# An 11x11 after a 31x31 depthwise convolution with group norms: normalisations divided between two engines, and statistics put ahead of x_hi

## The chip, the cores and the metric

The kernel runs on all 8 cores of one Trainium2 chip. The 192 channels are split into 24 per core, so the cores do the same work on other channels and exchange nothing. The metric is device time in microseconds of the slowest core. A core has TensorE (PE, with its weight loads PEld), VectorE (DVE), ScalarE (ACT), GpSimd (POOL) and SyncE (SP, which here only issues DMAs). Each engine runs its own instructions strictly in the order in which they are written, and waits at semaphores for the others.

## The reference

```
x = x + conv31x31(gn(x), weight) + bias      # depthwise, 192 channels, 56x56, batch 32
x = x + conv11x11(gn(x), kernels)            # depthwise, kernels built from 4 points

def gn(v):      # 32 groups of 6 channels, per image
    m, s = mean, var over (6 channels, 56, 56)
    return (v - m) / sqrt(s + 1e-5)
```

A core holds 4 groups of 6 channels. The second norm needs the statistics of the first convolution's result over all six channels of a group.

## The kernel before

Work is cut into 48 **jobs**, one per channel and convolution: 24 of the 31x31 convolution (FIRST, "31x31 jobs") and 24 of the 11x11 (SECOND). `order_of_jobs` writes them out by hand: jobs 0 to 8 are 31x31, then the two kinds alternate (jobs 9, 11, ..., 35 are 11x11, jobs 10, 12, ..., 34 and 36 are 31x31), 37 is the last 31x31 job, and 38 to 47 are 11x11. An image is held in four bands of 16 rows (32 images x 4 bands = 128 partitions) in `raw`, where the residual is added in place.

A job n goes through these steps, each on a fixed engine:

- ACT `normalise(n)`: raw -> images (L745).
- DVE `transpose_in(n)`: images -> xt (L1046).
- POOL `differences(n)`: column differences in xt (L705, L707, L709, L710 for a 31x31 job; L712 for an 11x11 job).
- ACT `high_inner`, `high_outer` (L761, L771): x_hi, the rounded part of xt; DVE `low_inner`, `low_outer` (L1056, L1061): x_lo, the rest.
- PE: stage 0 needs low_inner, the following stages need low_outer.
- ACT `copy_middle` (L782 to L788), DVE `combine`, `outputs`, `transpose_out` (L1068, L1076 to L1081, L1087): the result back into image layout, `yt`.
- `add_residual(n)`: yt added to raw, on POOL (L719) up to job 37, on DVE afterwards; it raises the semaphore `residual_added`.
- ACT `statistics2(n)` for a 31x31 job (L853 to L858): mean and squared deviation of the sum that add_residual has just written, for the second norm.

Everything before PE is made AHEAD = 2 jobs ahead: while PE is in job n, ACT makes x_hi of job n+2. An 11x11 job amid 31x31 jobs is transposed one job earlier still (`transposed_early`), so in the alternating part POOL's order of work for a pair of jobs is: differences(n+2), add_residual(n-1), differences(n+3), add_residual(n). For jobs 20 and 21: differences(22), add(19), differences(23), add(20), then differences(24). In the same part ACT goes, in job 21: copy_middle(21), normalise(24), x_hi of 23, statistics2(20).

x_hi and x_lo have three places (`place`): 31x31 jobs take turns with two, and 11x11 jobs amid them share one, so high_inner(23) waits until PE has done job 21.

A normalisation turns the six channels' statistics into a scale and a shift. For (FIRST, g) they come from DVE's `statistics1` (batch-norm statistics of x, two per channel, L1034, at the jobs of MEASURED_AT), for (SECOND, g) from statistics2. In `SPREAD` they are divided: ACT gathers the parts, DVE aggregates (`moments`), ACT makes the square root (`deviation`), DVE the reciprocal (`inverse`), ACT the rest (`write_norm`). Before the change (FIRST, 0), (FIRST, 1) and (SECOND, 0) are not in SPREAD: DVE makes them in one piece (`normalisation`, L974 to L1001) with ACT giving the root. They fall into jobs 3 (FIRST, 1) and 6 (SECOND, 0); the others into jobs 12, 16, 24, 28 and 39.

The wait that matters below is in statistics2:

```python
def statistics2(n):
    g, c = JOBS[n][1:]
    act.wait_ge(residual_added, n + 1)
```

## Time and profile before

| | us |
|---|---|
| median of 3 runs (range) | 499.6 (499.28 to 501.22) |
| the profiled execution, device time | 499.43 |
| its span on the slowest core (core 7) | 497.9 |
| PE busy | 426.7 (86%) |
| DVE busy | 389.8 (78%) |
| POOL busy | 330.2 (66%) |
| ACT busy | 281.2 (56%) |

The rows further down are of core 7. A timeline row gives start, duration, engine, line of the kernel, operation, tiles and shapes, and in brackets the idle time of the engine ahead of it and what ended that idle time. "L853 <- POOL raw L719" means that line 853 waited for what line 719 wrote.

### The profile page before, as it was taken

The page shows a single profiled execution, that of the slowest core. Times are in us where ns is not written, and L with a number is a line of the kernel's source. Part 1 is how long each engine was busy: PE and PEld are TensorE (multiplying, and loading weights), DVE is VectorE, ACT ScalarE, POOL GpSimd, SP SyncE. Part 2 cuts the span into 40 slices and gives each one's busy share as a digit, 9 for nine tenths or more (in the row PEclk, how much of TensorE's full clock was granted, in tenths as well). Part 3 has the DMA queues.
Part 4 walks back from the last instruction along what each step waited for, and adds up shares of the span by engine and source line. Part 5 has one row for each costly group of instructions (what it writes and reads, how often), then busy time and mean ns, then how long its engine had stood idle before and what let it go on. Part 6 is the DMA issues. An engine that isn't in the chain of part 4 may idle for free.

```text
span 497.9 us, 9295 instructions; the slowest of 8 cores (496.1 to 497.9 us)
## 1 busy us (share of the span) xinstructions
PE 426.7 (86%) x3096; PEld 404.0 (81%) x3096; DVE 389.8 (78%) x459; ACT 281.2 (56%) x472; POOL 330.2 (66%) x211
## 2 busy tenths in 40 slices
PE   0089999697979999899999998899999999777994
PEld 0079999597969998799989997899998998655773
DVE  5765557768766898897898998897888757688996
ACT  6251542447554947747756467567674644885441
POOL 9674485177718686698779777779779793513330
PEclk9999999998997999899999999899999999899998
DMA  7598979999999999598999899699869930172522
GB/s 193 141 193 187 215 191 180 205 176 189 199 206 205 229 185 196 104 253 213 184 182 193 257 218 203 109 255 201 149 124 264 200 55 1 27 199 65 169 113 111
DMA packets 123779, 86.35 MB, mean 173 GB/s; under 512 B 68324, under 2 KB 120676, under 8 KB 122068
## 3 DMA queue, kind: packets, MB, share of 16 engines
q1 hardware_dynamic: 123304, 85.74, 83.5%
q8 instruction: 25, 0.41, 0.4%
q14 instruction: 22, 0.18, 0.1%
q10 hardware_dynamic: 428, 0.02, 0.1%
HBM read 73.34 MB, written 12.40 MB: 172 GB/s over the span
## 4 chain that ended last, share of the span: by engine, by line
issue 26%; DVE 24%; POOL 23%; ACT 13%; PE 10%; DMA 2%; DVEq 1%; SPq 0%; ACTq 0%; POOLq 0%
PE acc L1262 10%; POOL xt L705 7%; DVE xt L1046 6%; POOL xt L709 5%; DVE acc L1076 5%; POOL xt L712 4%; POOL xt L710 4%; ACT x_hi L771 3%; POOL raw L719 3%; DVE x_lo L1056 3%; DVE part L1034 3%; ACT images L745 2%; DMA raw<-x 2%; ACT unread L858 2%; DVE yt L1087 2%
## 5 line engine op out<-in xcount | busy, mean ns | idle before, releaser
L1262 PE MATMUL acc<-x_hi,toep 128*112 128x224 f32 (+3 forms) x2064 | 416.1, 300 | 64.7 <-DVE x_lo L1056 38.3
L1262 PEld LDWEIGHTS acc<-x_hi,toep 128*112 128x112 f32 x2064 | 329.0, 187 | 82.6 <-issue 73.7
L1262 PE MATMUL acc<-x_lo,toep 128*112 128x224 f32 (+4 forms) x1032 | 309.6, 300 | 0.0
L1262 PEld LDWEIGHTS acc<-x_lo,toep 128*112 128x112 f32 x1032 | 193.2, 187 | 4.4
L719 POOL TENSOR_TENSOR raw<-yt,raw 128x896 f32<-128x896 f32 x38 | 107.2, 2822 | 21.9 <-DVE yt L1087 21.9
L1061 DVE TENSOR_TENSOR x_lo<-xt,x_hi 128x960 fp32r<-128x960 f32 (+1 forms) x48 | 89.5, 1865 | 14.2 <-ACT x_hi L771 14.2
L771 ACT ACTIVATE x_hi<-xt 128x960 fp32r<-128x960 f32 (+1 forms) x48 | 57.9, 1205 | 68.3 <-POOL xt L710 56.4
L712 POOL TENSOR_TENSOR xt<-xt 128x960 f32<-128x960 f32 x24 | 54.5, 2269 | 56.7 <-DVE xt L1046 56.5
L705 POOL TENSOR_TENSOR xt<-xt 128x960 f32<-128x960 f32 x20 | 45.3, 2263 | 65.4 <-DVE xt L1046 65.0
L1076 DVE TENSOR_TENSOR acc<-acc,yt 128x896 f32<-128x896 f32 x48 | 51.9, 1081 | 28.4 <-PE acc L1262 24.3
L1056 DVE TENSOR_TENSOR x_lo<-xt,x_hi 128x480 fp32r<-128x480 f32 (+1 forms) x48 | 57.8, 1204 | 19.3 <-ACT x_hi L761 18.9
L745 ACT ACTIVATE images<-raw,norm 128x896 f32<-128x896 f32 x48 | 55.4, 1154 | 30.8 <-DVE xt L1046 25.8
L1046 DVE STREAM_TRANSPOSE xt<-images 128x960 f32<-128x960 f32 x48 | 56.2, 1170 | 9.1 <-ACT images L745 7.0
L1087 DVE STREAM_TRANSPOSE yt<-acc 128x896 f32<-128x896 f32 x48 | 53.0, 1104 | 4.0 <-DVE acc L1076 0.5
L761 ACT ACTIVATE x_hi<-xt 128x480 fp32r<-128x480 f32 (+1 forms) x48 | 33.3, 694 | 35.7 <-PE acc L1262 16.5
L858 ACT ACTIVATE unread<-raw,part 96x896 bf16<-96x896 f32 (+1 forms) x48 | 41.0, 854 | 3.1 <-ACT part L855 0.4
L853 ACT ACTIVATE unread<-raw 128x896 bf16<-128x896 f32 x24 | 22.6, 942 | 28.8 <-POOL raw L719 28.8
L709 POOL TENSOR_TENSOR xt<-xt 128x512 f32<-128x512 f32 x20 | 31.9, 1596 | 0.0
L710 POOL TENSOR_TENSOR xt<-xt 128x512 f32<-128x512 f32 x20 | 30.9, 1544 | 0.0
L1034 DVE BATCH_NORM_STATS2 part<-raw 128x6 f32<-128x448 f32 (+1 forms) x48 | 26.4, 607 | 0.0
L707 POOL TENSOR_TENSOR xt<-xt 128x512 f32<-128x512 f32 x20 | 25.9, 1294 | 0.0
L1068 DVE TENSOR_TENSOR yt<-acc,yt 128x448 f32<-128x448 f32 x20 | 12.1, 607 | 10.5 <-ACT yt L786 9.6
(86 smaller groups left out, 192.5 us busy)
## 6 DMA issues: line engine op xcount, KB each, us to landing
out<-raw SPq DMA_DIRECT2D x7, 1344.0 KB, 7.8
toep<-padded SPq DMA_DIRECT2D x20, 460.0 KB
toep<-padded SPq DMA_DIRECT2D x24, 368.0 KB
raw<-x SPq DMA_DIRECT2D x6, 1344.0 KB, 9.8
toep<-padded SPq DMA_DIRECT2D x20, 390.0 KB
toep<-padded SPq DMA_DIRECT2D x24, 312.0 KB
toep<-padded SPq DMA_DIRECT2D x20, 310.0 KB
toep<-padded SPq DMA_DIRECT2D x24, 248.0 KB
```

The source lines that it names most:

```text
L705: nc.gpsimd.tensor_tensor(outer_differences(), shifted_even(), repeated_odd(), ALU.subtract).then_inc(xd_ready, 1)
L709: nc.gpsimd.tensor_tensor(*inner_differences(1), ALU.subtract)
L712: nc.gpsimd.tensor_tensor(outer_differences(), repeated_odd(), shifted_even(), ALU.subtract).then_inc(xd_ready, 1)
L719: nc.gpsimd.tensor_tensor(rows, y_tile(n).rearrange("p (j h e) -> p h j e", h=HB, e=2), rows, ALU.add).then_inc(residual_added, 1)
L745: nc.scalar.activation(image[:, :, 1:1 + W], raw_rows(g, c), ACT.Identity, bias=norm[:, g % 2, 0:1], scale=norm[:, g % 2, 1:2]).then_inc(x ...
L771: nc.scalar.activation(high_part, source, ACT.Copy).then_inc(hi_outer_ready, 1)
L1046: nc.vector.transpose(transposed(), image.rearrange("p h (j e) -> p j h e", e=2)[:, :, ::-1, :]).then_inc(xt_ready, 1)
L1056: nc.vector.tensor_tensor(low_part, source, high_part.bitcast(F32), ALU.subtract).then_inc(lo_inner_ready, 1)
L1061: nc.vector.tensor_tensor(low_part, source, high_part.bitcast(F32), ALU.subtract).then_inc(lo_outer_ready, 1)
L1076: common = nc.vector.tensor_tensor(outer(n), outer(n), p2(n).unsqueeze(1).to_broadcast([P, 2, JH * B]), ALU.add)
L1087: nc.vector.transpose(y_tile(n).rearrange("p (i s b) -> p s i b", s=2, b=B), outer(n).rearrange("p s (i b) -> p s i b", b=B)).then_inc(ima ...
L1262: last = nc.tensor.matmul(dst, matrix(n, w, part), src[:, cols].rearrange("p (j b) -> p j b", b=B), start=(m == matrices[0][0] and part == ...
```

## The change

Three things are changed.

- SPREAD becomes all norms but the first, so (FIRST, 1) in job 3 and (SECOND, 0) in job 6 are divided between ACT and DVE too. For (SECOND, 0) ACT gathers within job 6, since the statistics of job 5 are made there.
- `waits_for_own(n)` is true where x_hi of job n+2 takes the place that job n itself holds: jobs 0 to 6, and 9, 11, 13, ..., 33. There ACT now runs statistics2(n-1) and the deviation ahead of high_inner(n+2) and high_outer(n+2). Elsewhere the order stays.
- MEASURED_AHEAD starts statistics1 one to three jobs earlier and spreads it over more jobs, and x's half 4 is loaded at job 7, not 8.

```diff
--- before.py
+++ after.py
@@ -176,6 +176,11 @@
     return is_first(n) != is_first(n - 1) != is_first(n - 2) != is_first(n - 3)
 
 
+def waits_for_own(n):
+
+    return n + AHEAD < len(JOBS) and before_with(n + AHEAD, place) == n
+
+
 def copied_ahead(n):
 
     return 0 < n < len(JOBS) - 1 and not is_first(n - 1) and is_first(n) and is_first(n + 1)
@@ -196,9 +201,9 @@
 
 JUST_NORMED = [AT[(*x, 0)] for x, n in NORM_AT.items() if n + AHEAD + 1 == AT[(*x, 0)]]
 
-SPREAD = [x for x in NORMS if x[1] >= (2 if x[0] == FIRST else 1)]
-
-MEASURED_AHEAD = {1: (1, 1, 1, 0, 0, 0), 2: (3, 3, 2, 1, 1, 1), 3: (3, 3, 2, 1, 1, 1)}
+SPREAD = NORMS[1:]
+
+MEASURED_AHEAD = {1: (2, 2, 2, 1, 1, 1), 2: (4, 4, 3, 2, 1, 1), 3: (6, 4, 3, 2, 1, 1)}
 MEASURED_AT = {}
 for g, n in NORM1_AT.items():
     for c in range(CG):
@@ -208,7 +213,7 @@
 STORED_AT = {}
 for h in range(X_HALVES):
     STORED_AT.setdefault(AT[(SECOND, h // 2, CH * (h % 2) + CH - 1)] + 2, []).append(h)
-LOADED_AT = {1: [2], 2: [3], 8: [4], 9: [5]}
+LOADED_AT = {1: [2], 2: [3], 7: [4], 9: [5]}
 for h in range(X_RING, X_HALVES):
     LOADED_AT.setdefault(AT[(SECOND, (h - X_RING) // 2, CH * ((h - X_RING) % 2) + CH - 1)] + 3, []).append(h)
 
@@ -840,10 +845,7 @@
 
                 g, c = JOBS[n][1:]
                 act.wait_ge(residual_added, n + 1)
-                if g == 1 and c == 0:
-
-                    act.wait_ge(norm_chain, (NORMS.index((SECOND, 0)) + 1) * NORM_STEPS)
-                elif g > 1 and c == 0:
+                if g > 0 and c == 0:
 
                     act.wait_ge(parts_gathered, (SPREAD.index((SECOND, g - 1)) + 1) * BANDS)
                 if ordinal(n) > 0:
@@ -916,7 +918,7 @@
                 nc.scalar.activation(rows2_part(0).bitcast(F32R)[:, :, :, f2.D:f2.L], sums2, ACT.Copy).then_inc(w2_hi_ready, 1)
 
             for n in range(len(JOBS)):
-                spread = [x for x in NORMS_AT[n] if x in SPREAD]
+                spread = NORMS_AT[n]
                 if not copied_ahead(n):
                     copy_middle(n)
                 if n + AHEAD in JUST_NORMED:
@@ -928,19 +930,26 @@
                     normalise(n + AHEAD + 1)
                 if copied_ahead(n + 1):
                     copy_middle(n + 1)
-                high_inner(n + AHEAD)
+                if waits_for_own(n):
+                    if n > 0 and is_first(n - 1):
+                        statistics2(n - 1)
+                    for x in spread:
+                        if x == (SECOND, 0):
+                            gather(*x)
+                        deviation(*x)
+                    high_inner(n + AHEAD)
+                    high_outer(n + AHEAD)
+                else:
+                    high_inner(n + AHEAD)
+                    for x in spread:
+                        deviation(*x)
+                    high_outer(n + AHEAD)
+                    if n > 0 and is_first(n - 1):
+                        statistics2(n - 1)
                 for x in spread:
-                    deviation(*x)
-                high_outer(n + AHEAD)
-                if n > 0 and is_first(n - 1):
-                    statistics2(n - 1)
-                for x in NORMS_AT[n]:
-                    if x in SPREAD:
-                        write_norm(*x)
-                    else:
-                        root(NORMS.index(x))
+                    write_norm(*x)
                 for x in NORMS_AT.get(n + 1, []):
-                    if x in SPREAD and x[0] == SECOND:
+                    if x[0] == SECOND and x[1] > 0:
                         gather(*x)
                 if n == 1:
                     lay_taps2()
@@ -1168,13 +1177,11 @@
                 def measure():
                     for g, c in MEASURED_AT.get(n, []):
                         statistics1(g, c)
-                    for norm in NORMS_AT[n]:
-                        if norm not in SPREAD:
-                            normalisation(*norm)
-
-                spread = [x for x in NORMS_AT[n] if x in SPREAD]
+
+                spread = NORMS_AT[n]
                 for x in spread:
-                    moments(*x)
+                    if x != (SECOND, 0):
+                        moments(*x)
 
                 def inverses():
                     for x in spread:
@@ -1197,6 +1204,8 @@
                     measure()
                 elif is_nested(n):
                     combine(n)
+                    if (SECOND, 0) in spread:
+                        moments(SECOND, 0)
                     if left and holder < n:
                         low_inner(ahead)
                         inverses()
```

On ACT, in job 21 (S1.0, the seventh of the 11x11 jobs; every odd job from 9 to 33 looks the same, with other rows only around a norm), the instructions before the change are these; x_hi of job 23 is L761 and L771, statistics2 of job 20 is L853 to L858:

```order
201 L788 ACTIVATE yt<-acc 128x448 [waits middle_done,residual_added]
202 L745 ACTIVATE images<-raw,norm 128x16x56 [waits xt_ready]
203 L761 ACTIVATE x_hi<-xt 128x480 [waits xt_ready,conv_done]
204 L771 ACTIVATE x_hi<-xt 128x960 [waits xd_ready]
205 L853 ACTIVATE unread,sum<-raw 128x896 [waits residual_added,parts2_ready]
206 L855 ACTIVATE part<-sum,inverse_count 128x1 [waits sum_chain]
207 L858 ACTIVATE unread,part<-raw,part 96x896 [waits mean_chain]
208 L858 ACTIVATE unread,part<-raw,part 32x448
209 L784 ACTIVATE yt<-acc,bias_all 128x7x32 [waits middle_done,residual_added]
```

After it, at the same place (line numbers are those of the changed kernel, five or two higher):

```order
222 L793 ACTIVATE yt<-acc 128x448 [waits middle_done,residual_added]
223 L750 ACTIVATE images<-raw,norm 128x16x56 [waits xt_ready]
224 L855 ACTIVATE unread,sum<-raw 128x896 [waits residual_added,parts2_ready]
225 L857 ACTIVATE part<-sum,inverse_count 128x1 [waits sum_chain]
226 L860 ACTIVATE unread,part<-raw,part 96x896 [waits mean_chain]
227 L860 ACTIVATE unread,part<-raw,part 32x448
228 L766 ACTIVATE x_hi<-xt 128x480 [waits xt_ready,conv_done]
229 L776 ACTIVATE x_hi<-xt 128x960 [waits xd_ready]
230 L789 ACTIVATE yt<-acc,bias_all 128x7x32 [waits middle_done,residual_added]
```

The four statistics instructions, with their wait for `residual_added`, have moved ahead of the two of x_hi.

On DVE, at the end of job 3 and the start of job 4, the norm of group 1 (FIRST, 1) stands in one piece before the change, behind three channels' statistics:

```order
89 L1034 BN_STATS part1<-raw 128x6
90 L1034 BN_STATS part1<-raw 96x6
91 L974 MEMSET small 32x1
92 L982 COPY gathered<-part1 32x72 x3
93 L982 COPY gathered<-part1 32x36
94 L984 MEMSET small 32x1
95 L985 BN_AGGR small<-gathered 32x2
96 L987 TENSOR_SCALAR small<-small 32x1
97 L989 RECIPROCAL small<-small 32x1
98 L992 SCALAR_TENSOR_TENSOR small<-small 32x1
101 L1001 TENSOR_SCALAR norm1<-small 32x2 x4
102 L1046 STREAM_TRANSPOSE xt<-images 128x15x2x32
```

After it, in job 3 from its transpose_in to the transpose_in of job 4:

```order
82 L1043 BN_STATS part1<-raw 128x6
83 L1043 BN_STATS part1<-raw 96x6
84 L1055 STREAM_TRANSPOSE xt<-images 128x15x2x32
85 L1019 MEMSET small 32x1
86 L1020 BN_AGGR small<-gathered 32x2
89 L1085 TENSOR_TENSOR acc<-acc,yt 128x2x448
90 L1096 STREAM_TRANSPOSE yt<-acc 128x2x14x32
91 L1065 TENSOR_TENSOR x_lo<-xt,x_hi 128x768
92 L1025 RECIPROCAL small<-small 32x1
93 L1070 TENSOR_TENSOR x_lo<-xt,x_hi 128x1536
94 L1055 STREAM_TRANSPOSE xt<-images 128x15x2x32
```

The statistics are one job earlier, the aggregation is at the start of job 3, the reciprocal is between the two parts of x_lo, and the rest is gone from DVE.

## Rows read from the trace of the kernel before

**Rows 1.** The page's first line.
```profile
span 497.9 us, 9295 instructions; the slowest of 8 cores (496.1 to 497.9 us)
```

**Rows 2.** Waits in 160 to 400 us: waiter, releaser, total us, times, longest.
```profile
POOL xt L705 <- DVE xt L1046: 40.0, 13, 4.2
...
ACT unread L853 <- POOL raw L719: 28.8, 12, 2.8
...
PE acc L1262 <- DVE x_lo L1061: 10.0, 9, 2.4
```

**Rows 3.** Timeline of POOL, 261 to 280 us: differences(22) to differences(24).
```profile
261.65 2.26 POOL L705 TENSOR_TENSOR xt<-xt 128x960 f32<-128x960 f32 x1 [2.94 <-DVE xt L1046]
...
265.12 2.08 POOL L709 TENSOR_TENSOR xt<-xt 128x512 f32<-128x512 f32 x1
267.16 1.28 POOL L710 TENSOR_TENSOR xt<-xt 128x512 f32<-128x512 f32 x1
268.41 2.16 POOL L719 TENSOR_TENSOR raw<-yt,raw 128x896 f32<-128x896 f32 x1
...
272.74 3.65 POOL L719 TENSOR_TENSOR raw<-yt,raw 128x896 f32<-128x896 f32 x1
279.33 2.27 POOL L705 TENSOR_TENSOR xt<-xt 128x960 f32<-128x960 f32 x1 [2.94 <-DVE xt L1046]
```

**Rows 4.** Timeline of ACT in job 21.
```profile
272.15 0.59 ACT L761 ACTIVATE x_hi<-xt 128x480 fp32r<-128x480 f32 x1
...
276.54 0.95 ACT L853 ACTIVATE unread<-raw 128x896 bf16<-128x896 f32 x1 [2.65 <-POOL raw L719]
...
280.00 0.45 ACT L784 ACTIVATE yt<-acc,bias_all 128x224 f32<-128x224 f32 x1
```

**Rows 5.** Timeline of DVE in jobs 20 and 21.
```profile
270.79 3.62 DVE L1061 TENSOR_TENSOR x_lo<-xt,x_hi 128x1536 fp32r<-128x1536 f32 x1
...
275.33 1.57 DVE L1056 TENSOR_TENSOR x_lo<-xt,x_hi 128x480 fp32r<-128x480 f32 x1
...
277.90 1.17 DVE L1046 STREAM_TRANSPOSE xt<-images 128x960 f32<-128x960 f32 x1
```

**Rows 6.** Timelines of ACT, DVE and POOL in job 9, 166 to 171 us.
```profile
166.41 0.58 ACT L761 ACTIVATE x_hi<-xt 128x480 fp32r<-128x480 f32 x1
...
167.09 0.66 DVE L1056 TENSOR_TENSOR x_lo<-xt,x_hi 128x480 fp32r<-128x480 f32 x1 [0.50 <-ACT x_hi L761]
...
169.07 1.17 DVE L1046 STREAM_TRANSPOSE xt<-images 128x960 f32<-128x960 f32 x1
...
170.50 2.25 POOL L705 TENSOR_TENSOR xt<-xt 128x960 f32<-128x960 f32 x1 [4.21 <-DVE xt L1046]
```

**Rows 7.** Timelines of DVE, then ACT, around the norms in jobs 3, 6 and 12.
```profile
91.38 2.71 DVE L1034 BATCH_NORM_STATS2 part<-raw 96x6 f32<-96x448 f32 x5
...
87.24 1.49 ACT L771 ACTIVATE x_hi<-xt 128x1536 fp32r<-128x1536 f32 x1 [3.56 <-POOL xt L710]
...
97.35 0.54 ACT L786 ACTIVATE yt<-acc 128x448 f32<-128x448 f32 x1
99.41 1.16 ACT L745 ACTIVATE images<-raw,norm 128x896 f32<-128x896 f32 x1 [1.52 <-DVE norm L1001]
...
141.01 1.16 ACT L745 ACTIVATE images<-raw,norm 128x896 f32<-128x896 f32 x1 [1.29 <-DVE norm L1001]
...
197.36 0.29 ACT L827 ACTIVATE small<-small 32x1 f32<-32x1 f32 x1 [0.17 <-DVE small L1016]
...
200.22 0.55 ACT L788 ACTIVATE yt<-acc 128x448 f32<-128x448 f32 x1
```

**Rows 8.** Windows of jobs 5, 8 and 22 with 23: length, busy us by engine, then granted clock, DMA share, GB/s.
```profile
93.20:111.70 18.50, 13.16 (x109) 12.84 (x108) 12.22 (x26) 6.73 (x10) 8.87 (x5) 0.91 1.10 190
...
139.30:158.00 18.70, 14.45 (x110) 14.19 (x110) 11.42 (x19) 10.24 (x16) 9.68 (x5) 0.82 1.15 209
270.10:287.80 17.70, 16.85 (x137) 16.27 (x136) 16.93 (x19) 10.46 (x16) 14.76 (x8) 1.00 0.93 242
```

## The prediction

> **What bounds the kernel now.** I read the page's head for the span, then the waits of the alternating part (160 to 400 us, where 31x31 and 11x11 jobs take turns), then the timelines of POOL, ACT and DVE over one pair of jobs, and last the windows. No single engine is full there. In the waits [rows 2] PE waits for the outer x_lo (L1061), ACT's statistics wait for POOL's residual add (28.8 us in 12 times), and POOL's differences wait for DVE's transposition (40.0 us in 13 times). The timeline of POOL [rows 3] shows a pair as an unbroken chain: from 261.65 to the end of the second residual add at 272.74 + 3.65 = 276.39, which is 14.74 us, then 2.94 idle, and the next chain starts at 279.33. Period 17.68 us. The windows [rows 8] show PE busy 16.85 of 17.70 at full clock in such a pair. So PE and the loop through POOL and DVE are nearly equal, and POOL's slack is those 2.94 us a pair.
>
> What POOL waits for in them is a loop. The transposition of the next 31x31 job stands on DVE behind both parts of x_lo of the 11x11 job [rows 5]: L1056 at 275.33, L1046 at 277.90. These need x_hi from ACT, made at 272.15 [rows 4]. The statistics come after x_hi there, at 276.54, after an idle 2.65 us: they wait for the residual add that ends at 276.39. That is 4.2 us later than x_hi starts.
>
> **The change, 1: statistics ahead of x_hi.** In jobs 9, 11, ..., 33 the wait for `residual_added` now stands ahead of x_hi. Queued behind it on ACT are L761 and L771; DVE waits for these with both parts of x_lo and, behind them in its order, the transposition of the next 31x31 job; POOL's next chain waits for that. And the add that ACT waits for is the last piece of POOL's previous chain. So POOL's chain and the way round through ACT and DVE, which overlap today, become one loop with nothing beside it. No new instruction is needed for this; the order is enough.
>
> Length of the way round, from the end of the residual add to the start of L705:
> - to the start of the statistics 276.54 - 276.39 = 0.15;
> - the statistics 280.00 - 276.54 = 3.46 [rows 4];
> - x_hi, x_lo, transposition, start of differences: the chain in job 9 [rows 6] runs back to back with POOL idle, as it will be now: 170.50 - 166.41 = 4.09. (The same way in job 21 takes 279.33 - 272.15 = 7.18, as DVE is busy with other work ahead of it and POOL's adds stretch L1056 to 1.57.)
>
> Sum 7.70 us of POOL idle a pair, against the present idle. There are 13 such pairs, and the idle ones of today are exactly the 13 waits of 40.0 us [rows 2], 4.21 in the first [rows 6] and 2.94 in most. The change costs 13 x 7.70 - 40.0 = 100.1 - 40.0 = **+60.1 us**. Period of a plain pair: 14.74 + 7.70 = 22.44 us.
>
> Is POOL's chain itself still 14.74? Relative to its start nothing of DVE's work moves: x_hi of the 31x31 job waits for L705, not for the statistics. The row shows L709 at 2.08 and L710, of the same shape, at 1.28; L719 at 3.65 and at 2.16 [rows 3]; the long ones lie under DVE's x_lo, and L1061 itself takes 3.62 [rows 5]. I keep these 0.80 + 1.49 us, as the outer x_lo of the 31x31 job still comes 270.79 - 261.65 = 9.1 us after POOL's start. The other bound is that both vanish: chain 12.45.
>
> The Trainium skill ("SBUF — State Buffer", "Who interferes with whom") says that a DVE instruction with two SBUF inputs and a GpSimd instruction that reads SBUF exclude one another, and that the one that comes second blocks fully. By that rule the stretch depends on the overlap alone, so it stays where the overlap stays, which gives the +60.1; by the bare rows without overlap it would be +30.4.
>
> PE is no obstacle: its pair needs 16.85 us, and gets 22.44. Its idle of 5.6 us a pair will however slow its clock: where it was idle 5.3 and 4.3 us, the windows show 0.91 and 0.82 [rows 8], that is 0.09 x 18.5 = 1.7 and 0.18 x 18.7 = 3.4 us of work lost. Even 3.4 a pair is under 5.6, so I count nothing.
>
> **2: the two early norms divided.** In jobs 3 and 4 the first image of group 1 is normalised at 99.41, straight after DVE's norm [rows 7]; PE is idle 18.50 - 13.16 = 5.3 us in that window [rows 8]. Now DVE's three channels of statistics are a job earlier and DVE's serial part is gone; ahead of that image ACT has x_hi of job 5, the tail of the norm (200.22 - 197.36 = 2.9 us, as in job 12 [rows 7]) and the two copies of the middle (0.54 for L786 [rows 7], 0.45 for L784 [rows 4], together some 0.9 as they overlap a little). x_hi of job 5 ends at 87.24 + 1.49 = 88.7; I take it 1.6 later, since half of the moved statistics (2.71 us for five [rows 7], so 3.3 for the six) are not covered. 90.3 + 2.9 + 0.9 = 94.1: **5.3 us earlier**. The second norm (image at 141.01) is likewise made by ACT ahead of the copy of the middle of job 7. In jobs 4 to 6 the statistics now stand ahead of x_hi by some 3.5 us, 2 of them uncovered, but POOL's differences cover the rest. Walking the three engines through these jobs I get 133.4 for that image, **7.6 us earlier**, and 7.8 at the residual add of job 8, from which the alternating part starts. Bounds: nothing (the moved statistics eat it), and 7.2 + 7.4 = 14.6, if jobs 5 and 8 (18.5 and 18.7 us) both came down to 11.3, about what is left of the 17.70 of a pair without its 11x11 job and idle time. I take 7.8, from the walk.
>
> **3: statistics of x spread, x's half 4 loaded a job earlier.** In the alternating part DVE gets time it does not need, since it waits for ACT. In the norm pairs (jobs 12 and 24) ACT's gather waits for DVE's statistics; these are two channels now, not three, but what follows is held by POOL's add of that pair, so I count 0.1 us, that is nothing. If the earlier reads found their half of x not landed, DVE would stand for a few us once; bound 3 us. The end, from the differences of job 36 on, has the same order as now: nothing.
>
> **Sum.** 499.43 (profiled execution; its span is 497.9 [rows 1], 1.5 us less) + 60.1 - 7.8 = 551.7. The profiled execution is 0.2 us from the median of the runs, so I predict **552 us**, 10% slower.
>
> **Rivals.**
> - *The overlap on POOL vanishes.* The shifted x_lo no longer meets POOL's work, the chain shrinks by 2.29 us a pair: 13 x 2.29 = 29.8, so 522 us. For it: a shift of 0.2 us between L712 and L1061 decides which blocks which. Against: the time is then moved from one to the other, not saved. 10%.
> - *PE's clock stays low.* If each pair's idle keeps PE at 1.2 GHz throughout, a pair needs 2 x 16.85 = 33.7 us of PE and the loop is PE's: 16 us a pair more, 13 x 16 = 208, about 700 us; if it loses more than 5.6 us in only some pairs, 560 to 580. For it: the clock fell in both windows with long idle times. Against: it was back at full within the same window. 6% in all. The Trainium skill ("TensorE: Matmul & The Clock Gate", "HAM oscillation — how this bites in real kernels") describes a kernel that falls to the low clock in each round of its loop; by that rule the clock would fall in each pair here, and the traces so far agree as to single gaps.
> - *The loop is longer than the sum or the early gain is missing*: 552 + 7.8 = 560, or a half microsecond a pair, 6.5. 14%, inside the range.
> - *Not slower: the statistics do not wait.* If the residual add were done by the time ACT comes to the statistics (272.15 - 3.46 = 268.7 or before, against 276.39 now), x_hi would not move and only the early gain would be left: 499.4 - 7.8 = 492 us. It decides at 7.7 us earlier adds; POOL would have to add before the differences of the next 11x11 job and not after, and its order is unchanged. 3%.
> - *No change to speak of*: the early gain and a wait in few pairs cancel. 1%.
>
> **Numbers.** The forecast with its spread (545 to 560) holds 66%, a longer loop or missing gain 14% (to 566), 10% at 522 to 540, 6% above, 4% not slower. I give 534 to 566. A measurement of this kernel tells 0.5% (2.5 us) from no change. Faster 0.03, same 0.01, slower 0.96.
>
> **What the new profile would show.** The group "x_hi L761 waits for POOL" or "unread waits for POOL raw" with some 13 waits; POOL's idle ahead of L705 near 7.7 us, 13 times, about 100 us; a period of 22.4 us; DVE's x_lo L1056 waiting for ACT over 4 us a pair; PE idle over 5 us a pair with granted clock below 1. The first image of group 1 near 94 us and that of the second norm near 133. What would make me wrong: a period under 20, statistics that start without waiting, or a PE that waits in no pair.

## The result, and the profile after

The changed kernel takes 546.9 us in the median of four runs (545.5 to 550.6), beside 500.4 us for the kernel before on the same chip; the ratio is 1.095, interval 1.093 to 1.097. The forecast was 552 with 534 to 566. The profiled execution took 545.53 us. One execution of "late behind" and one of "all behind" fell into a slower state of the chip, in which the cores of one die show a lower granted clock, and the times given below leave them out. Line numbers of the changed kernel stand 5 higher on ACT's and POOL's lines and 9 higher on DVE's and PE's, 2 higher for the statistics: L710 for L705, L766 for L761, L855 for L853, L1055 for L1046, L1065 for L1056.

The page's first line (that of before in [rows 1]):

```profile
span 544.0 us, 9299 instructions; the slowest of 8 cores (542.2 to 544.0 us)
```

The slowest core is now core 1, and that of before was core 7. So that one core stands beside itself, I use core 1 for both from here on; its span before was 497.2 us. The difference to explain is 544.0 - 497.2 = 46.8 us.

The waits from 150 to 455 us on core 1 (waiter, releaser, total us, times, longest), which answer to [rows 2]:

```profile
POOL xt L710 <- DVE xt L1055: 101.5, 13, 8.1
DVE x_lo L1065 <- ACT x_hi L766: 83.8, 25, 5.4
...
ACT unread L855 <- POOL raw L724: 45.1, 12, 4.3
PE acc L1271 <- DVE x_lo L1070: 39.7, 12, 4.2
...
PE acc L1271 <- DMA toep<-padded: 5.8, 1, 5.8
```

The first line is the old 40.0 us in 13 waits, now 101.5 in the same 13. The third says what stands at the head of the queue: ACT waits at the statistics for the residual add, and x_hi waits behind them. The second and fourth are the same delay as it arrives at DVE and PE.

One pair on POOL, 266 to 293 us (answers to [rows 3]; in brackets the idle time before an instruction, and who ended it):

```profile
266.24 3.65 POOL L724 TENSOR_TENSOR raw<-yt,raw 128x896 f32<-128x896 f32 x1
277.62 2.27 POOL L710 TENSOR_TENSOR xt<-xt 128x960 f32<-128x960 f32 x1 [7.73 <-DVE xt L1055]
...
281.10 2.00 POOL L714 TENSOR_TENSOR xt<-xt 128x512 f32<-128x512 f32 x1
...
288.62 3.64 POOL L724 TENSOR_TENSOR raw<-yt,raw 128x896 f32<-128x896 f32 x1
```

and between the end of the add at 269.89 and L710 at 277.62, ACT ([rows 4]) and then DVE ([rows 5]):

```profile
270.04 0.95 ACT L855 ACTIVATE unread<-raw 128x896 bf16<-128x896 f32 x1 [4.24 <-POOL raw L724]
...
273.50 0.60 ACT L766 ACTIVATE x_hi<-xt 128x480 fp32r<-128x480 f32 x1
```

```profile
274.20 0.66 DVE L1065 TENSOR_TENSOR x_lo<-xt,x_hi 128x480 fp32r<-128x480 f32 x1 [4.21 <-ACT x_hi L766]
...
276.18 1.17 DVE L1055 STREAM_TRANSPOSE xt<-images 128x960 f32<-128x960 f32 x1
```

Read them as one line of time: add ends 269.89, statistics 270.04, x_hi 273.50, x_lo 274.20, transposition 276.18, POOL 277.62. The way round is 0.15 + 3.46 + 4.12 = 7.73 us with POOL idle throughout. POOL's chain is then 292.26 - 277.62 = 14.64 us, and the period 22.37; before it was 17.68.

PE in two pairs of jobs (columns as in [rows 8]):

```profile
290.50:312.90 22.40, 18.34 (x135) 17.78 (x136) 16.48 (x19) 10.57 (x16) 14.68 (x8) 0.88 0.99 200
268.20:290.50 22.30, 19.19 (x135) 18.58 (x135) 15.35 (x16) 10.58 (x16) 14.57 (x8) 0.88 0.66 161
```

PE is idle 4.1 and 3.1 us in these two stretches, its granted clock is 0.88 on average, and its own work grows from 16.85 to 18.3 and 19.2 us. It still fits into the period.

The early part. Images (L745, now L750) and the residual add of job 8 on core 1, first of the kernel before:

```profile
98.10 1.16 ACT L745 ACTIVATE images<-raw,norm 128x896 f32<-128x896 f32 x1 [1.52 <-DVE norm L1001]
...
140.41 1.17 ACT L745 ACTIVATE images<-raw,norm 128x896 f32<-128x896 f32 x1 [1.29 <-DVE norm L1001]
...
162.18 3.51 POOL L719 TENSOR_TENSOR raw<-yt,raw 128x896 f32<-128x896 f32 x1 [0.43 <-DVE yt L1087]
```

and of the changed one, with x_hi and the tail of the norm ahead of the first image:

```profile
86.50 1.49 ACT L776 ACTIVATE x_hi<-xt 128x1536 fp32r<-128x1536 f32 x1 [1.54 <-POOL xt L715]
87.89 0.28 ACT L832 ACTIVATE small<-small 32x1 f32<-32x1 f32 x1
...
90.59 0.45 ACT L789 ACTIVATE yt<-acc,bias_all 128x224 f32<-128x224 f32 x1
...
91.36 1.15 ACT L750 ACTIVATE images<-raw,norm 128x896 f32<-128x896 f32 x1
...
128.67 1.16 ACT L750 ACTIVATE images<-raw,norm 128x896 f32<-128x896 f32 x1
...
151.15 3.55 POOL L724 TENSOR_TENSOR raw<-yt,raw 128x896 f32<-128x896 f32 x1
```

The first image after a norm comes 6.7 us earlier, the second 11.7, and the add of job 8 ends at 154.70 instead of 165.69, 11.0 us earlier (10.9 to 13.1 over the eight cores).

### The profile page after: what moved, and what is told of

Same layout as the page of the kernel before. It is cut to its first block, busy times and chain, and to the rows that moved or that the text cites. A ratio compares the mean times of both kernels' runs of the same rounds, so it can differ in the third digit from the quotient of the medians.

```text
span 544.0 us, 9299 instructions; the slowest of 8 cores (542.2 to 544.0 us)
## 1 busy us (share of the span) xinstructions
PE 443.8 (82%) x3096; PEld 419.3 (77%) x3096; DVE 381.4 (70%) x433; ACT 289.4 (53%) x500; POOL 329.8 (61%) x211
## 4 chain that ended last, share of the span: by engine, by line
issue 24%; POOL 22%; ACT 15%; PE 14%; DVE 14%; SPq 6%; DMA 4%; ACTq 0%; DVEq 0%; POOLq 0%
PE acc L1271 14%; POOL raw L724 9%; POOL xt L710 5%; SPq L552 5%; POOL xt L714 5%; DVE xt L1055 5%; ACT unread L860 3%; ACT unread L855 3%; ACT x_hi L776 3%; DVE acc L1085 2%; DVE yt L1096 2%; DMA toep<-padded 2%; DMA raw<-x 2%; POOL xt L717 2%; ACT x_hi L766 2%
## 5 line engine op out<-in xcount | busy, mean ns | idle before, releaser
L1271 PE MATMUL acc<-x_hi,toep 128*112 128x224 f32 (+3 forms) x2064 | 432.7, 308 | 93.8 <-DVE x_lo L1070 43.3
L1271 PEld LDWEIGHTS acc<-x_hi,toep 128*112 128x112 f32 x2064 | 341.7, 194 | 113.2 <-issue 104.0
L1271 PE MATMUL acc<-x_lo,toep 128*112 128x224 f32 (+4 forms) x1032 | 317.2, 307 | 0.0
L1271 PEld LDWEIGHTS acc<-x_lo,toep 128*112 128x112 f32 x1032 | 200.6, 194 | 4.6
L724 POOL TENSOR_TENSOR raw<-yt,raw 128x896 f32<-128x896 f32 x38 | 108.8, 2865 | 20.0 <-DVE yt L1096 19.9
L710 POOL TENSOR_TENSOR xt<-xt 128x960 f32<-128x960 f32 x20 | 45.2, 2262 | 120.7 <-DVE xt L1055 120.7
L1065 DVE TENSOR_TENSOR x_lo<-xt,x_hi 128x480 fp32r<-128x480 f32 (+1 forms) x48 | 44.9, 935 | 94.3 <-ACT x_hi L766 94.0
L1070 DVE TENSOR_TENSOR x_lo<-xt,x_hi 128x960 fp32r<-128x960 f32 (+1 forms) x48 | 96.3, 2006 | 14.2 <-ACT x_hi L776 14.2
L717 POOL TENSOR_TENSOR xt<-xt 128x960 f32<-128x960 f32 x24 | 53.8, 2242 | 49.9 <-DVE xt L1055 49.7
L750 ACT ACTIVATE images<-raw,norm 128x896 f32<-128x896 f32 x48 | 55.4, 1154 | 52.9 <-DVE xt L1055 50.7
L1055 DVE STREAM_TRANSPOSE xt<-images 128x960 f32<-128x960 f32 x48 | 56.2, 1172 | 9.8 <-ACT images L750 7.8
L766 ACT ACTIVATE x_hi<-xt 128x480 fp32r<-128x480 f32 (+1 forms) x48 | 33.7, 701 | 33.0 <-POOL xt L710 19.0
L855 ACT ACTIVATE unread<-raw 128x896 bf16<-128x896 f32 x24 | 22.6, 943 | 45.8 <-POOL raw L724 45.8
L714 POOL TENSOR_TENSOR xt<-xt 128x512 f32<-128x512 f32 x20 | 35.2, 1762 | 0.0
L712 POOL TENSOR_TENSOR xt<-xt 128x512 f32<-128x512 f32 x20 | 26.0, 1300 | 0.0
L715 POOL TENSOR_TENSOR xt<-xt 128x512 f32<-128x512 f32 x20 | 25.8, 1288 | 0.0
L793 ACT ACTIVATE yt<-acc 128x448 f32<-128x448 f32 x24 | 12.9, 538 | 8.6 <-PE acc L1271 5.3
```

The source lines that it names most:

```text
L710: nc.gpsimd.tensor_tensor(outer_differences(), shifted_even(), repeated_odd(), ALU.subtract).then_inc(xd_ready, 1)
L714: nc.gpsimd.tensor_tensor(*inner_differences(1), ALU.subtract)
L717: nc.gpsimd.tensor_tensor(outer_differences(), repeated_odd(), shifted_even(), ALU.subtract).then_inc(xd_ready, 1)
L724: nc.gpsimd.tensor_tensor(rows, y_tile(n).rearrange("p (j h e) -> p h j e", h=HB, e=2), rows, ALU.add).then_inc(residual_added, 1)
L750: nc.scalar.activation(image[:, :, 1:1 + W], raw_rows(g, c), ACT.Identity, bias=norm[:, g % 2, 0:1], scale=norm[:, g % 2, 1:2]).then_inc(x ...
L1055: nc.vector.transpose(transposed(), image.rearrange("p h (j e) -> p j h e", e=2)[:, :, ::-1, :]).then_inc(xt_ready, 1)
```

## The experiments

Each kernel starts from the changed one ("after") or the one before, as its expectation or the text says. The kernel before took 500.1 to 500.5 us beside all of them. Where an edit adds lines, the line numbers behind it stand higher; the tiles (xt, x_hi, x_lo, yt, raw) say which work a row is.

**Late behind.** The statistics go back behind x_hi in the alternating part only; the early part of the change stays.

```
 def waits_for_own(n):
-    return n + AHEAD < len(JOBS) and before_with(n + AHEAD, place) == n
+    return n < 9 and before_with(n + AHEAD, place) == n
```

> The changed kernel, but in the alternating part (jobs 9 to 33) ACT makes the statistics behind x_hi, as before the change; jobs 0 to 6, the divided norms and the spread statistics of x stay changed. Theory (all of the loss is the wait ahead of x_hi in the 13 pairs): POOL's idle ahead of its differences falls from 101.5 us in 13 waits back to some 40, and the early gain of 11 us (the residual add of job 8 ends at 154.7 instead of 165.7 on the same core) stays: 500.4 - 11 - 2 = 487 to 489 us. Rival 1 (part of the loss is the divided norms or the spread statistics): it stays above 500. Rival 2 (the early gain is taken back by the toeplitz loads, for which PE waited 5.9 us in job 11 of the changed kernel): 492 to 496 us.

Measured 494.2 us, ratio 0.988 (0.985 to 0.992). So the order in the alternating part costs 546.9 - 494.2 = 52.7 us net, and without it the change is a gain of 1.2%. But 487 to 489 was not reached; it is the second rival (492 to 496) that came. The trace shows two places where data come late, both behind SP's long row of loads. On core 3 the waits of PE in 150 to 455 us:

```profile
PE acc L1271 <- DMA toep<-padded: 10.9, 2, 8.4
```

The other is on DVE, ahead of statistics of x that stand earlier than before. I show it from the later kernel "second block early", core 7, which has it as well, and below it SP's queue on that core:

```profile
177.98 0.06 DVE L1032 MEMSET wait_carrier<- 1x1 f32 x1 [7.21 <-DMA raw<-x]
```

```profile
147.97 15.41 SPq L552 DMA_DIRECT2D toep<-padded  x13
163.43 0.93 SPq L581 DMA_DIRECT2D raw<-x  x1
164.45 26.21 SPq L552 DMA_DIRECT2D toep<-padded  x18
```

The load of x stands between 13 and 18 loads of weights; it is issued at 163.43 and DVE gets it at 177.98. The 13 and 18 are the weight loads of that row between 148 and 191 us. In "late behind" itself DVE's wait is 5.4, 6.9 and 5.6 us on cores 1, 3 and 7 (0.8 to 6.9 over all eight). The kernel before has no such wait on these cores, and the changed one 0 to 1.9 us.

Which of the two waits ends last can be read in "late behind" on core 1:

```profile
173.34 0.68 PE L1271 MATMUL acc<-x_hi,toep 128*112 128x448 f32 x1 [8.14 <-DMA toep<-padded]
...
179.13 0.06 DVE L1032 MEMSET wait_carrier<- 1x1 f32 x1 [5.40 <-DMA raw<-x]
...
180.85 1.10 DVE L1085 TENSOR_TENSOR acc<-acc,yt 128x896 f32<-128x896 f32 x1 [0.56 <-PE acc L1271]
```

PE, late by its weights, is the last to come, 0.56 us behind DVE's statistics of x (1.67 and 0.53 on cores 3 and 7). So both waits stand side by side, and removing one leaves the other. POOL's next L710 starts at 184.96; in the kernel before it started at 187.69. Of the 8.7 us by which the L710 ahead of it came earlier, 2.7 are left.

**Late ahead only.** The kernel before with nothing but the move of the statistics, in jobs 9 to 33.

```
+                own = 9 <= n < len(JOBS) - AHEAD and before_with(n + AHEAD, place) == n
+                if own and is_first(n - 1):
+                    statistics2(n - 1)
                 high_inner(n + AHEAD)
...
-                if n > 0 and is_first(n - 1):
+                if not own and n > 0 and is_first(n - 1):
                     statistics2(n - 1)
```

> The kernel before, with one part of the change alone: in jobs 9 to 33 the statistics stand ahead of x_hi. Theory: 13 pairs with 7.73 us of POOL idle instead of 40.0 us in all, so 500.4 + 61 = 560 to 563 us. Rival (the loss needs the early shift or the DMA wait too): clearly under 550 us.

Measured 560.5 us, ratio 1.121: 60.3 us above the 500.2 beside it, against a term of 60.1 in the prediction. Its waits have the same first line:

```profile
POOL xt L705 <- DVE xt L1049: 101.5, 13, 8.1
```

This is the cleanest run of the study: one part, alone, at its predicted price. It is more than the 52.7 us of "late behind", where the early gain is not kept whole once the loop is gone.

**All behind.** Statistics behind x_hi in the early jobs too, except in job 6, where the gather of a normalisation needs them (`return n == 6`).

> As e1, but the statistics stand behind x_hi in jobs 0 to 5 too (in job 6 they stay ahead, since the divided norm needs them). By the walk of the prediction the statistics ahead of x_hi cost the early jobs some 2 us each in jobs 4 and 5: this is then 2 to 4 us faster than e1. Rival (ahead, they leave ACT free for the copies of the middle, for which PE waited 4.9 us before the change): 3 to 6 us slower than e1.

Measured 495.3 us, ratio 0.992 (0.989 to 0.994): no difference to "late behind" that these runs can tell, so neither the 2 to 4 us faster that I expected nor the rival's 3 to 6 slower. The traces say why. The residual add of job 8 ends at 161.7, 158.4 and 160.6 us on cores 1, 3 and 7, against 156.7, 154.5 and 153.2 with the statistics ahead. So the early order is worth 4 to 7 us at that point, and nothing at the end: here DVE waits 1.1, 0 and 0 us for x, there 5.4, 6.9 and 5.6, and PE waits 3.9, 1.3 and 1.9 us for weights, there 8.1, 10.9 and 9.7. On core 1 POOL's next L710 starts at 185.03 here and at 184.96 there. Who comes earlier waits longer for the loads.

**Old spread.** "Late behind" with the table of the statistics of x and the load of x's half 4 as in the kernel before.

```
-MEASURED_AHEAD = {1: (2, 2, 2, 1, 1, 1), 2: (4, 4, 3, 2, 1, 1), 3: (6, 4, 3, 2, 1, 1)}
+MEASURED_AHEAD = {1: (2, 2, 2, 1, 1, 1), 2: (3, 3, 2, 1, 1, 1), 3: (3, 3, 2, 1, 1, 1)}
-LOADED_AT = {1: [2], 2: [3], 7: [4], 9: [5]}
+LOADED_AT = {1: [2], 2: [3], 8: [4], 9: [5]}
```

> As e1, but the statistics of x for groups 2 and 3 are made in the jobs of before the change, and x's half 4 is loaded at job 8 again. Theory: in the pair of job 24 POOL's chain was 15.3 us with the spread and 17.4 without, job 12's was equal in both; so this is 2 us slower than e1 (1 to 3). Rival (the earlier load and statistics get in the way of the toeplitz loads of jobs 10 and 12): 1 to 4 us faster than e1.

Measured 496.0 us, ratio 0.991 (0.989 to 0.994), 1.8 us above "late behind" with overlapping intervals. Inconclusive as a time, but the traces say two things. First, in the pair of job 24 POOL's chain is 17.40 us here and 15.31 in "late behind", so the spread of the statistics is what shortens it. Second, six of the eight cores do not wait for x at all (4.2 and 0.5 us on cores 3 and 7), yet the time is no better: PE waits 7.8 to 12.1 us for weights there. So the wait for x alone does not take the early gain.

**Add first.** The changed kernel with POOL's residual add ahead of the differences that are laid early, in all jobs.

```
             for n in range(len(JOBS)):
+                early = [k for k in transposed_during(n) if k == n + AHEAD + 1]
                 for k in transposed_during(n):
-                    differences(k)
+                    if k not in early:
+                        differences(k)
                 if not adds_on_vector(n):
                     add_residual(n)
+                for k in early:
+                    differences(k)
```

> The changed kernel with POOL's order altered alone: the residual add of job n stands ahead of the differences of job n+3, not behind them. Theory (the pair is one loop through that add): the add of the 31x31 job can start some 2 us earlier in each of 13 pairs, when its image is there (it ends 9.2 us after POOL's start), so the period goes from 22.4 to 20.2 to 20.7: 13 x 1.7 to 2.2 = 22 to 29 us less, 518 to 525 us. Rival (PE with its lower clock, or POOL's own busy time, is the bound of the pair): less than 8 us gained.

Measured 560.3 us, ratio 1.120: slower by 13, where 20 to 30 faster was expected. POOL on core 7:

```profile
261.20 2.24 POOL L710 TENSOR_TENSOR xt<-xt 128x960 f32<-128x960 f32 x1
...
270.47 3.52 POOL L724 TENSOR_TENSOR raw<-yt,raw 128x896 f32<-128x896 f32 x1 [2.61 <-DVE yt L1100]
273.94 2.27 POOL L717 TENSOR_TENSOR xt<-xt 128x960 f32<-128x960 f32 x1
282.60 2.15 POOL L724 TENSOR_TENSOR raw<-yt,raw 128x896 f32<-128x896 f32 x1 [6.39 <-DVE yt L1100]
284.71 2.25 POOL L710 TENSOR_TENSOR xt<-xt 128x960 f32<-128x960 f32 x1
```

The chain is indeed short: L710 stood at 261.20 and the add of the 31x31 job ends at 273.99, 12.79 us. But the edit moved the other add as well, that of the 11x11 job, ahead of L710. That add needs an output transposition that stands on DVE behind the transposition POOL used to start on. So the way round became 284.71 - 273.99 = 10.72. Sum 23.51 against 22.36, 1.15 us a pair, 15 us over 13 pairs. The trace agrees with a loop of these pieces (the time rose by 13.4); I had not worked out which adds the edit moves.

**Short square.** The changed kernel with the second squared deviation of the statistics over 1 element instead of 448; the variance of the last band is left out.

```
-... (slice(B * (BANDS - 1), P), HALF)):
+... (slice(B * (BANDS - 1), P), 1)):
```

> The changed kernel; the second squared deviation of the statistics (last band, 32 x 448) reads one element per partition, so the last band's variance is left out of the second norm. Statistics get about 0.45 us shorter. Theory (ACT's statistics lie in the loop in 13 pairs): 13 x 0.45 = 6 us less, 541 us. Rival (they are covered): no change that can be measured.

Measured 541.1 us, ratio 1.083 (1.080 to 1.086), 5.8 us less than the changed kernel. The instruction went from 0.66 to 0.29 us, 0.37 saved, and 13 pairs of it are 4.8 us; the ratio's interval is 1.5 us either way. POOL's idle went with it, from 7.73 to 7.37 (core 5):

```profile
276.17 2.27 POOL L710 TENSOR_TENSOR xt<-xt 128x960 f32<-128x960 f32 x1 [7.37 <-DVE xt L1055]
```

ACT's busy share is 53%, and still this piece of its work is paid at full price by the kernel: that is what "on the loop" means.

**Second block early.** "Late behind", with the weights of the second 11x11 job issued one job earlier on SP, ahead of the 31x31 weights that are needed later.

```
+                if n == AT[(SECOND, 0, 0)] - 1:
+                    load_second(sp, 1, BAND_ORDER)
                 for h in LOADED_AT.get(n, []):
...
-                if n == AT[(SECOND, 0, 0)]:
-                    load_second(sp, 1, BAND_ORDER)
```

> As e1 (statistics behind x_hi in the alternating part), with the load of the second 11x11 weight block issued at the end of job 8's turn on SyncE instead of behind the 31x31 weights in job 9's. Theory (the early gain is taken back by the wait for just that block, 8.4 us in job 11 of e1): 4 to 7 us faster than e1's 495, 488 to 491. Rival (it is bandwidth: another load is late instead): as e1, within 2 us.

Measured 492.8 us, ratio 0.985 (0.983 to 0.987), 1.4 us less than "late behind" with overlapping intervals, so a gain of this edit by itself is not shown; 488 to 491 was expected. PE's waits for weights on core 3 fell from 10.9 to this:

```profile
PE acc L1271 <- DMA toep<-padded: 2.5, 1, 2.5
```

The wait of DVE for x stayed (4.3, 7.5 and 7.2 us on cores 1, 3 and 7), and it is now the last to end: on core 7 DVE goes from the wait's end at 177.98 to the transposition at 181.69 without idling, and PE no longer holds it. This is the other half of what "old spread" shows: there the wait for x was mostly gone and the weights still came late, here the reverse. No kernel here removes both, so that the two together would give the 487 to 489 is argued and not shown. Nor is it shown that SP's order is at fault rather than bandwidth: the DMA engines are busy throughout that stretch, in the kernel before too (a share of 1.02 to 1.11 in each 10 us from 150 to 190 on core 1).

**Second block early, add first.** The same with POOL's order of "add first".

> e9 with POOL's residual add ahead of the differences of job n+3, as in e5. In the kernel before, residual add -> statistics -> x_hi of the next 31x31 job (6.4 us) -> x_lo to transposition on DVE (14.3) -> POOL's chain (14.7) sum to 35.4 us, exactly two pairs of 17.68. Theory (that loop over two pairs is the bound): the add 1.7 to 2.2 us earlier gives half of it per pair, 11 to 14 us less than e9, 476 to 479. Rival (DVE's 16.9 us of busy time or PE's 16.9 bound the pair): less than 5 us.

Measured 540.2 us, ratio 1.081, far from the 476 to 479 expected. The expectation had the same flaw as that of "add first". In addition x_hi of the 11x11 job, which stands ahead of the statistics here, now waits for a difference behind the add. From one L710 to the next it is 274.38 - 252.11 = 22.3 us on core 7, and POOL waits 4.6 to 5.0 us for an output transposition ahead of the add of the 11x11 job.

**Add first for 31x31 jobs only.** The edit that "add first" should have been, on the changed kernel:

```
-                early = [k for k in transposed_during(n) if k == n + AHEAD + 1]
+                early = [k for k in transposed_during(n) if k == n + AHEAD + 1 and is_first(n)]
```

> The changed kernel with one edit on POOL: the residual add of a 31x31 job stands ahead of the difference of the inner taps (L717) of the 11x11 job that is laid early, while the add of an 11x11 job stays behind the next 31x31 job's differences, as it was. Theory of the one-pair loop: the chain of POOL loses about the 2.24 us of L717, held back to the transposition it needs (DVE L1096 ends at 286.79), so 14.64 becomes 12.8 us; the way round stays 7.7 us, since L717 still ends 4 us before ACT is through with the statistics. Period of a pair 20.5 instead of 22.36, 13 times: 24 us off, 519 to 527 us. Rival (POOL's order is not what the loop hangs on, DVE or ACT is): 539 us or more.

Measured 529.1 us, ratio 1.061 (1.055 to 1.067): 17.8 us below the changed kernel, 2 above the expected range. POOL on core 1:

```profile
272.18 2.25 POOL L710 TENSOR_TENSOR xt<-xt 128x960 f32<-128x960 f32 x1 [5.51 <-DVE xt L1059]
...
281.47 3.48 POOL L724 TENSOR_TENSOR raw<-yt,raw 128x896 f32<-128x896 f32 x1 [0.47 <-DVE yt L1100]
284.91 2.26 POOL L717 TENSOR_TENSOR xt<-xt 128x960 f32<-128x960 f32 x1
292.68 2.26 POOL L710 TENSOR_TENSOR xt<-xt 128x960 f32<-128x960 f32 x1 [5.52 <-DVE xt L1059]
```

The period is 20.50, as worked out: from the end of the add to L710 it is 292.68 - 284.95 = 7.73, and the chain 12.77. The idle before L710 is shorter only because L717 now lies inside the way round. What I had wrong is the number of pairs. Starts of L710 on core 1 lie this far apart:

```
after    20.88 22.26 25.13 22.36 22.80 22.35 22.36 22.67 23.03 22.32 22.39 22.38 22.35
this run 20.83 20.49 25.14 20.52 20.93 20.53 20.50 20.82 22.98 20.50 20.58 20.52 20.52
```

Three pairs, the first and the two in which a normalisation falls, do not change; 10 pairs gain 1.85, and 18.4 us is what the row shows. A price per pair has to be multiplied by the pairs whose loop it is.

**The same in "second block early".**

> The same edit on POOL in the kernel that was fastest (statistics behind x_hi in the alternating part, second block of images loaded one job earlier; 492.8 us, period 17.7). There x_hi of the 11x11 job stands ahead of the statistics on ACT, and would now wait for a difference that stands behind the residual add. From the end of one add to the next: L717 2.24, x_hi 0.6, x_lo 0.7 and 1.2, transposition 1.2, hand-overs 0.5, together 6.4 us, and the chain of 12.8 us: a period of 19.2 instead of 17.7, 13 times: 20 us more, 508 to 518 us. If the two-pair loop went on setting the time, 490 to 496 us.

Measured 523.9 us, ratio 1.048 (1.046 to 1.049): slower than the 492.8 it started from, as expected, but by 31 and not by 20. The way round is as worked out: on core 7 the add ends at 263.43 and L710 starts at 269.89, 6.46 us. The chain is not: the next add of the 31x31 job waits 1.70 us for the output transposition (L1100), where it waits 0.47 in the run above, and ends at 283.93. That is 14.04 us instead of 12.8, and a period of 20.5. The pair before it on the same core has the period that was worked out (269.89 - 250.61 = 19.28, with a wait of 0.49), and comparing the two shows what holds the transposition back:

```profile
254.00 0.96 DVE L1069 TENSOR_TENSOR x_lo<-xt,x_hi 128x768 fp32r<-128x768 f32 x1 [1.32 <-ACT x_hi L770]
254.09 2.01 POOL L714 TENSOR_TENSOR xt<-xt 128x512 f32<-128x512 f32 x1
...
273.36 1.30 POOL L714 TENSOR_TENSOR xt<-xt 128x512 f32<-128x512 f32 x1
273.39 2.08 DVE L1069 TENSOR_TENSOR x_lo<-xt,x_hi 128x768 fp32r<-128x768 f32 x1 [1.07 <-ACT x_hi L770]
```

Where x_lo of the inner taps starts just ahead of POOL's L714, it takes 0.96 us and L714 the 2.01; where L714 starts 0.03 us ahead, x_lo takes 2.08, and all that DVE does behind it, the output transposition too, comes 1.1 us later. The sum had x_lo at its short length.

**Statistics deferred.** "Second block early", with the statistics of most 31x31 jobs made one job later, between x_hi of the inner and of the outer taps, where ACT stands idle.

```
                     high_inner(n + AHEAD)
...
+                    if deferred(n - 2):
+                        statistics2(n - 2)
                     high_outer(n + AHEAD)
-                    if n > 0 and is_first(n - 1):
+                    if n > 0 and is_first(n - 1) and not deferred(n - 1):
                         statistics2(n - 1)
```

> The fastest kernel so far (492.8 us) with the statistics of the 31x31 jobs 10 to 32 made one job later on ACT, between x_hi of the inner and of the outer taps, where ACT stands idle for 3.6 us a pair; jobs whose sums a normalisation gathers at once are left. Theory of the two-pair loop (residual add, statistics, x_hi of the next 31x31 job, x_lo and transposition, POOL's chain: 35.4 us for two pairs): without the statistics the loop is 3.4 us shorter over two pairs, and DVE's 16.9 us of work a pair becomes the bound; some 0.7 us a pair over 11 to 13 pairs, 483 to 487 us. Rival (the loop is not what sets the period, POOL's chain and DVE in turn do): 491 us or more.

Measured 492.1 us, ratio 0.984 (0.983 to 0.986), the same as 492.8; 483 to 487 was expected. The statistics are out of the way of x_hi altogether and nothing moved: the period of the plain pairs stays 17.63 to 17.77. So the loop over two pairs through the statistics is not what holds the period. DVE on core 7:

```profile
351.01 0.96 DVE L1072 TENSOR_TENSOR x_lo<-xt,x_hi 128x768 fp32r<-128x768 f32 x1 [2.12 <-ACT x_hi L771]
...
356.73 3.63 DVE L1077 TENSOR_TENSOR x_lo<-xt,x_hi 128x1536 fp32r<-128x1536 f32 x1
...
361.28 1.58 DVE L1072 TENSOR_TENSOR x_lo<-xt,x_hi 128x480 fp32r<-128x480 f32 x1
...
363.85 1.17 DVE L1062 STREAM_TRANSPOSE xt<-images 128x960 f32<-128x960 f32 x1
...
368.64 0.96 DVE L1072 TENSOR_TENSOR x_lo<-xt,x_hi 128x768 fp32r<-128x768 f32 x1 [2.12 <-ACT x_hi L771]
```

From x_lo at 351.01 to the end of the transposition at 365.02 DVE runs without a gap over 0.2 us, 14.0 us. POOL's inner difference, x_hi and the hand-overs take the other 3.6 until the next x_lo at 368.64. Read so, it is a loop over one pair, 17.63 us long.

**Common addition ahead.** The last kernel, with one addition taken out of those 14.0 us and put into DVE's wait of 2.12.

```
                     if left and holder < n:
+                        if n >= 9:
+                            outputs_common(n)
                         low_inner(ahead)
```

> The kernel with the statistics deferred (492.1 us) with one edit on DVE: in the 31x31 jobs from 10 on, the first addition of the outputs (acc<-acc,yt over 128x896, 1.07 us) stands ahead of x_lo of the inner taps of the 31x31 job two ahead, where DVE waits 1.1 to 2.1 us for x_hi, and no longer between the early transposition and the rest of the outputs. Theory, read from that kernel's trace: the period of 17.65 is a loop over one pair through DVE's order: x_lo of the inner taps, 14.0 us of DVE without a wait until the transposition of the next 31x31 image ends, then POOL's inner difference 2.3, x_hi 0.85 and hand-overs, 3.6 us. The addition then starts when the last product of the job is done, 0.6 us later than x_lo starts now, and the stretch behind it is 1.07 us shorter: 0.4 to 0.5 us less a pair, 17.2, over 12 pairs 5 to 6 us: 485 to 489 us. Rival 1 (POOL and ACT set the loop, DVE's order does not): 491 to 494. Rival 2 (PE ends later than I read, and x_lo waits behind the addition): 494 or more.

Measured 491.9 us, ratio 0.983 (0.980 to 0.986): no change, where 3 to 7 us were expected. DVE on core 7:

```profile
350.10 1.10 DVE L1094 TENSOR_TENSOR acc<-acc,yt 128x896 f32<-128x896 f32 x1 [1.94 <-PE acc L1287]
351.11 1.39 DVE L1072 TENSOR_TENSOR x_lo<-xt,x_hi 128x768 fp32r<-128x768 f32 x1
...
367.76 1.10 DVE L1094 TENSOR_TENSOR acc<-acc,yt 128x896 f32<-128x896 f32 x1 [1.97 <-PE acc L1287]
```

The period is 17.66. The addition waits for PE's last product, and x_lo behind it takes 1.39 instead of 0.96 us as it now lies under POOL's work. A loop through PE of the same length has taken the other's place. That the two come out within 0.1 us of one another, and of the period before, I cannot explain; what would lower the period of the kernel before stays open.

## Why the prediction was right, point by point

**The order in the alternating part (+60.1).** Measured +61.5 as the difference of the 13 waits, and 60.3 as a time of its own ("late ahead only"). The way round, put together as 0.15 + 3.46 + 4.09 = 7.70, is 7.72 to 7.78 in 10 of the 13 pairs and 8.0 to 8.1 in three. The 4.09 was the piece at risk: it came from one place, job 9, where the engines ran back to back [rows 6], and not from job 21, where the same stretch took 7.18. With the loop as the bound that stretch ran as in its emptiest example, in 4.12. "Short square" shows from the other side that the piece of the statistics it takes out was paid in full.

**POOL's chain (14.74 kept).** Measured 14.64, some 0.1 less in 11 pairs, 1.1 us in all; "late ahead only", which has none of the other parts, shows the same 14.6. L714 still takes 2.00 and the second L724 3.64 us, so the rival in which they shrink and the time is 522 is refuted. The shift on DVE left their neighbours as they were. The Trainium skill ("SBUF — State Buffer", "Who interferes with whom") has a GpSimd instruction that reads SBUF and a DVE instruction with two SBUF inputs exclude one another, so that overlap decides; the trace agrees, here and in "statistics deferred", where x_lo over 480 elements takes 1.58 us under the add and 0.66 in the pairs of the changed kernel where it is alone.

**The early gain (-7.8).** This is the mis-sized term: it measured -11.0 on core 1, and -10.9 to -13.1 over the eight cores. The two images that the prediction put near 94 and 133 us came at 91.4 and 128.7. Up to the first image it is 6.7 against 5.3. I had x_hi of job 5 come 1.6 us later, by the uncovered half of the moved statistics; its row shows 86.50 against 85.93 before, 0.6 later, and the tail of the norm with the copies took 91.36 - 87.99 = 3.4, not 3.8. From the first image to the second the kernel before needs 42.3 us and the changed one 37.3, 5.0 less against the 2.3 of my walk: the 2 us of uncovered statistics that I charged in jobs 4 to 6 are not there. "All behind" puts the early order of the statistics at 4 to 7 us at the add of job 8, a gain, where I had charged it as a cost; the rest of the 11 is left for the divided norms and the earlier statistics of x, which no run separates.

**The spread of the statistics (0).** The pair with the second normalisation of the alternating part (job 24) had a chain of 17.40 us on POOL before and has 15.30 now, 2.1 less, and "old spread" shows that this is the spread's doing; the one of job 12 did not change (17.41 and 17.41). I had assumed that POOL's add of the pair holds what follows; in job 24 it did not. With the 1.1 of POOL's chain that makes -3.2.

**The sum.** On core 1: 497.2 + 61.5 - 11.0 - 3.2 = 544.5, and the span is 544.0. The forecast was 5 us too high: the gains that it lacked are 3.2 and 3.2, and the waits were 1.4 dearer than said, so that errors of either sign in part cancelled. The range for the likeliest case alone (545 to 560) held it as well, near its lower end. One slip in the prediction changes nothing: the price without overlap is 60.1 - 29.8 = +30.3, not +30.4.

**PE.** The clock did cost something, and it was hidden, as said: 0.88 in the two stretches shown, PE's work up by 1.5 to 2.3 us, PE still idle 3 to 4 us. I had said idle over 5, which missed as I had not put the slower work against it. The rival in which PE stays at 1.2 GHz did not come: a mean of 0.88 between the two levels is mostly the upper one. By the rule of the Trainium skill ("TensorE: Matmul & The Clock Gate", "HAM oscillation — how this bites in real kernels") the clock falls in each round; the trace agrees for most pairs and not for all. In nine stretches of one pair each from 223.5 to 425.5 us the mean granted clock is 0.87 to 0.89 eight times (it stands at 0.50, the lower level, from 292 to 294 for instance), and it is 1.00 from 335.60 to 358.40, where PE had been idle 2.38 us just before, against 3.15 and 4.02 us before two of the others. Its price here was under the slack.

**The load of x.** I gave the earlier reads a bound of 3 us of DVE, once. In the changed kernel it is 0 to 2.6 us over the eight cores and hidden. In "late behind" and "second block early" it is 0.8 to 7.5 us and ends beside PE's wait for weights, for which the prediction had no term at all; "old spread" shows that the weights alone are enough to keep the early gain from the end. A wait that a slow loop hides comes due as soon as the loop is repaired.

**What the change was worth.** Its early part is good: with the alternating part left alone the kernel takes 494.2 us, 1.2% faster than before, and with one block of weights loaded earlier 492.8, 1.5% faster. The changed order of the statistics in the 13 pairs makes it 12.1% slower when it is made alone, and the whole change 9.5% slower.

## What to carry to other kernels

An instruction that waits, put at the head of an in-order engine's queue, costs what is queued behind it. Look whether the awaited work is itself downstream of that queue: then two chains that overlapped become one loop, and its length is the plain sum of its pieces. Take the pieces from a place where they ran back to back, and multiply by the rounds in which this loop is really the longest: here by 10 and not 13 in one experiment. Before a swap on one engine is costed, write down each instruction that the code's condition moves. When a repair brings less than the wait it removes, look for another late transfer that ends beside it before the next edit.

## What the runs showed of the hardware

A load of x of 1344 KB, queued on SP between rows of weight loads, took 14.5 us from its issue (163.43) to DVE's release (177.98); the median of the six such loads in the same run is 11.2 us, and 9.8 in the kernel before. Of two instructions on DVE and POOL that met within 0.1 us of one another, the one that started first kept its length and the other grew by 0.7 to 1.1 us ("the same in second block early"). Work taken off DVE need not shorten its row, since the rest slides under other work of POOL: in "statistics deferred" the pairs with and without 1.14 us of BATCH_NORM_STATS2 on DVE have periods of 17.75 and 17.64, and without it the x_lo over 480 elements lies under POOL's add and takes 1.58 instead of 0.64 us.
